# Two input slabs at the head of the load queue, their group sums accumulated in one column, and slab 0 normalised in two halves, in a four-layer expert MLP kernel

## The chip, the cores and the metric

The kernel runs on one core of a Trainium2 chip. The metric is device time in microseconds (us) of one execution, taken as the median of three runs.

## The reference, cut to what matters

The input `x` is (2, 8, 512, 256) in float32. Four residual layers are applied, one after the other; each normalises `x` over groups of channels (the second axis is the channel, so a group is two neighbouring "slabs" of 512 x 256 numbers) and sends it through one two-layer MLP per expert:

```python
def _gn(v, G=4, eps=1e-05):
    g = v.reshape(B_, G, C_ // G, H_, W_)
    m = jnp.mean(g, axis=(2, 3, 4), keepdims=True)
    s = jnp.var(g, axis=(2, 3, 4), keepdims=True)
    return ((g - m) / jnp.sqrt(s + eps)).reshape(v.shape)
...
x = x + mlp0(_gn(x))   # 8 experts, 256 -> 1024 -> 256, gelu, biases in layers 0 and 3
x = x + mlp1(_gn(x))
x = x + mlp2(_gn(x))
x = x + mlp3(_gn(x))
```

So 16 slabs pass through 4 layers, and nothing of a slab can be multiplied before both slabs of its group have been loaded and their mean and variance are known.

## The kernel before, in words

The work is a list of 32 groups `g` (4 layers x 8 experts). A group has J = 2 slabs `j` and K = 8 blocks `k` of 128 hidden units, so 16 tiles; a tile is `hidden(n)` (six products into `hid_ps`) and, three tiles later, `second(n)` (six products into `out_ps`). Every float32 product is made of three: high times high, high times low, low times high, with the operands split into a high part (`_hi`) and a rest (`_lo`). ScalarE makes the high part of the weights (`round_half`) and the gelu, GpSimd the low part of the weights (`lo_part`) and, from the second slab on, the normalised slabs (`normalise`), VectorE the low part of the gelu's result (`low_hidden`), the statistics and the transposes of the slabs. Group 0 takes its tiles slab by slab: all eight blocks of slab 0 come first.

Each engine follows its own list in program order, and semaphores order the engines among themselves. SyncE (SP) issues nearly all loads on one queue, in the order written: slab 0, the first halves of both weights (`load_half(0, 0)`), the biases, slabs 8 and 9 (`load_pair(4)`), the second halves of the weights, and so on. Slab 1 is issued beside it by ScalarE, on its own queue. A slab is four transfers of 128 KB.

The start, up to the first product of `hidden(0)`, is a chain over all engines. VectorE takes the statistics of slab 0 and of slab 1 (`x_statistics`, L496 and L498), transposes slab 0 (`turn_x`, L515), and makes the squared deviations (`x_deviations`, L530 to L541) from the sums over the partitions, which TensorE delivers with one small product (`spread_means`, L399). A second small product (`spread_vars`, L408) sums the deviations; `x_variances` (L550 to L554) makes the variance of it, GpSimd its power -1/2 (`x_deviation`, L318), and then VectorE normalises slab 0 whole, in three instructions (L601, L603, L605). GpSimd's list at the start is: low part of the first half of w1 (L261), L318, low part of the first half of w2 (L261 again), and so on. TensorE's list is: 22 warm-up products (L414), the two small products, two transposes of the biases (L419, L421), 11 more warm-up products (L425), `hidden(0)`. Each of these warm-up products appears in the trace as two instructions.

Of the kernel before, what the change touches and what calls it, by code (L numbers as in the profile page):

```python
# [5 lines left out]
F32 = mybir.dt.float32  # L6
F32R = mybir.dt.float32r
ALU = mybir.AluOpType
# [3 lines left out]
P = 128  # L12
E = 8
J = 2
S = E * J
N = 512
D = 256
F = 1024
C = D // P
K = F // P  # L20
B = 32
T = N // B
Q = P // B
# [7 lines left out]
EPS = 1e-5  # L31
# [28 lines left out]
def conv_layers(nc, x, w1s, b1s, w2s, b2s, out):  # L60

    x_v = x.rearrange("b e (t r) (q d) -> (b e) q r t d", r=B, q=Q)
# [5 lines left out]
    with ctx:  # L68
# [6 lines left out]
        def sem(name):  # L75
            return ctx.enter_context(nc.semaphore(name))

        resid = sb("resid", [P, S, C * N])
        x0 = sb("x0", [P, E, C * N])
# [59 lines left out]
        w1_ready = sem("w1_ready")  # L139
        w2_ready = sem("w2_ready")  # L140
        w2_used = sem("w2_used")
        xn_ready = sem("xn_ready")
        hid_done = sem("hid_done")
        gelu_done = sem("gelu_done")
# [29 lines left out]
        @block.sync  # L174
        def _(sp):
            def load_half(g, h):
                layer, e = divmod(g, E)
                if g > 0:
                    sp.wait_ge(w1_ready, 2 * g - 1 + h)
                sp.dma_start(w1_raw[:, :, h * HALF * P:(h + 1) * HALF * P],  # L180
                             w1_v[layer][e, :, :, h * HALF * P:(h + 1) * HALF * P]).then_inc(w1_loaded[h], 16)
                if g > 0:
                    sp.wait_ge(w2_ready, 2 * g - 1 + h)
                sp.dma_start(w2_raw[:, h * HALF:(h + 1) * HALF, :],
                             w2_v[layer][e, :, h * HALF:(h + 1) * HALF, :]).then_inc(w2_loaded[h], 16)

            def load_slab(pair, i):
                place = stage_of[pair][0]
                for q in range(Q):
                    sp.dma_start(stages[place][q * B:(q + 1) * B, i, :, :],  # L190
                                 x_v[2 * pair + i, q, :, :, :]).then_inc(x_loaded[place][i], 16)

            def load_pair(pair):
                for i in range(2):
                    load_slab(pair, i)

            def store(g, j):
                n = J * (g - E * (LAYERS - 1)) + j
                sp.wait_ge(y_turned, n + 1)
                for q in range(Q):  # L200
                    sp.dma_start(out_v[output_slab(g, j), q, :, :, :],
                                 blocks[q * B:(q + 1) * B, j, :, :]).then_inc(y_stored[j], 16)

            load_slab(0, 0)
            load_half(0, 0)
            for i, b in enumerate(b1s):
                sp.dma_start(b1_rows[i * E * K:(i + 1) * E * K, :],
                             b.rearrange("e (k p) -> (e k) p", p=P)).then_inc(bias_loaded, 16)
            for i, b in enumerate(b2s):
                sp.dma_start(b2_rows[i * E:(i + 1) * E, :], b).then_inc(bias_loaded, 16)  # L210
            load_pair(4)
            load_half(0, 1)

            load_half(1, 0)
            load_half(1, 1)

            sp.wait_ge(x_taken, 2)
            load_pair(1)
            sp.wait_ge(x_taken, 4)
            load_pair(5)  # L220
            load_half(2, 0)
            load_half(2, 1)
            sp.wait_ge(x_taken, 6)
            load_pair(2)
            sp.wait_ge(x_taken, 8)
            load_pair(6)
            load_half(3, 0)
            load_half(3, 1)
            sp.wait_ge(x_taken, 10)
            load_pair(3)  # L230

            sp.wait_ge(xn_ready, 3)
            load_pair(7)
            for g in range(4, G):
                load_half(g, 0)
                if g - 2 >= E * (LAYERS - 1):
                    for j in range(J):
                        store(g - 2, j)
                load_half(g, 1)
            for g in (LAST - 1, LAST):  # L240
                for j in range(J):
                    store(g, j)
            for j in range(J):
                sp.wait_ge(y_stored[j], 16 * Q * E)
# [3 lines left out]
        def _(pool):  # L248
# [9 lines left out]
            def lo_part(g, h, half_of, rounded, ready):  # L258
                raw, hi, lo = half_of(h)
                pool.wait_ge(rounded, 2 * g + h + 1)  # L260
                nc.gpsimd.tensor_tensor(lo, raw, hi.bitcast(F32), ALU.subtract).then_inc(ready, 1)  # L261
# [52 lines left out]
            def x_deviation(job):  # L314
                h0, h1, s0, s1 = X_JOBS[job]
                half, a0, a1 = slice(h0, h1), s0 // 2, s1 // 2
                pool.wait_ge(x_vars, job + 1)
                return nc.gpsimd.tensor_tensor(rstd[:, half, a0:a1], x_var[:, half, a0:a1],  # L318
                                               minus_half[:, half, 0:a1 - a0], ALU.pow)

            lo_part(0, 0, w1_half, w1_rounded, w1_ready)
            x_deviation(0).then_inc(x_norms, 1)
            lo_part(0, 0, w2_half, w2_rounded, w2_ready)
            lo_part(0, 1, w1_half, w1_rounded, w1_ready)
            lo_part(0, 1, w2_half, w2_rounded, w2_ready)
# [32 lines left out]
        def _(pe):  # L358
            def hidden(n):
                g, j, k = TILES[n]  # L360
                if k == 0:
                    pe.wait_ge(xn_ready, J * g + j + 1)
                if k % HALF == 0 and j == 0:
                    pe.wait_ge(w1_ready, 2 * g + k // HALF + 1)
                cols = slice(k * P, (k + 1) * P)
                o = hid_ps[:, n % LAG, :]
                for c in range(C):
                    toks = slice(c * N, (c + 1) * N)
                    hi, lo = xn_hi[:, g % 2, j, toks], xn_lo[:, g % 2, j, toks]
                    nc.tensor.matmul(o, w1_hi[:, c, cols], hi, start=(c == 0), stop=False)  # L370
                    nc.tensor.matmul(o, w1_hi[:, c, cols], lo, start=False, stop=False)  # L371
                    mm = nc.tensor.matmul(o, w1_lo[:, c, cols], hi, start=False, stop=(c == C - 1))  # L372
                mm.then_inc(hid_done, 1)
# [19 lines left out]
            def spread_means(job):  # L393
                h0, h1, s0, s1 = X_JOBS[job]
                n = (h1 - h0) * (s1 - s0)
                at = 256 + 32 * job
                pe.wait_ge(x_stats, X_JOB_STATS[job])
                o = small_ps[:, at:at + n].rearrange("p (h s) -> p h s", h=h1 - h0)
                nc.tensor.matmul(o, spread[:, :], x_mv[:, h0:h1, s0:s1, 0], start=True,  # L399
                                 stop=True).then_inc(means_spread, 1)  # L400

            def spread_vars(job):
                h0, h1, s0, s1 = X_JOBS[job]
                n = (h1 - h0) * (s1 - s0)
                at = 256 + 32 * job + 16
                pe.wait_ge(devs_made, job + 1)
                o = small_ps[:, at:at + n].rearrange("p (h s) -> p h s", h=h1 - h0)
                nc.tensor.matmul(o, spread[:, :], x_dev[:, h0:h1, s0:s1], start=True,  # L408
                                 stop=True).then_inc(vars_spread, 1)
# [2 lines left out]
            pe.wait_ge(ident_set, 2)  # L412
            for _ in range(2 * WARM_UP):
                nc.tensor.matmul(small_ps[:, 0:P], ident, ident, start=True, stop=True)  # L414
            spread_means(0)
            spread_vars(0)
            pe.wait_ge(bias_loaded, 16 * 4)
            n1, n2 = 2 * E * K, 2 * E
            nc.tensor.transpose(bias_ps[:, 0:n1], b1_rows, ident)  # L419
# [27 lines left out]
        def _(act):  # L447
# [14 lines left out]
                act.wait_ge(loaded[h], 16 * (g + 1))  # L462
                nc.scalar.activation(hi, raw, ACT.Copy).then_inc(rounded, 1)  # L463

            for q in range(Q):
                act.dma_start(blocks[q * B:(q + 1) * B, 1, :, :], x_v[1, q, :, :, :]).then_inc(x_loaded[0][1], 16)
            round_half(0, 0, w1_half, w1_loaded, w1_rounded)
            round_half(0, 0, w2_half, w2_loaded, w2_rounded)
            act.wait_ge(bias_ready, 1)
# [22 lines left out]
        def _(dve):  # L492
# [97 lines left out]
            def turn_y(slab, j, c):  # L590
                return nc.vector.transpose(blocks[:, j, :, c:W:C],
                                           resid[:, slab, c * N:(c + 1) * N].rearrange("p (t r) -> p t r", r=B))

            x_statistics(0)
            x_statistics(1)
            turn_x(0)
            x_deviations(0)
            turn_x(1)
            x_variances(0)
            dve.wait_ge(x_norms, 1)  # L600
            nc.vector.tensor_scalar(early, x0[:, 0, :], neg_mean[:, 0, 0:1], rstd[:, 0, 0:1], ALU.add, ALU.mult)  # L601
            dve.drain()
            nc.vector.tensor_copy(xn_hi[:, 0, 0, :], early)  # L603
            dve.drain()
            nc.vector.tensor_tensor(xn_lo[:, 0, 0, :], early, xn_hi[:, 0, 0, :].bitcast(F32),  # L605
                                    ALU.subtract).then_inc(xn_ready, 1)
            n1, n2 = 2 * E * K, 2 * E * C
            dve.wait_ge(bias_turned, 1)
            nc.vector.tensor_copy(b1_cols[:, :], bias_ps[:, 0:n1])
            nc.vector.tensor_copy(b2_cols[:, :], bias_ps[:, n1:n1 + n2]).then_inc(bias_ready, 1)  # L610
            x_statistics(2)
            x_statistics(3)

# [82 lines left out]
```

## Time and profile before

| | |
|---|---|
| median of 3 runs | 1432.31 us (1432.14 to 1433.97) |
| the profiled execution | 1434.23 us, of which 1432.4 us are the span from the first to the last instruction |
| TensorE (PE) busy | 1413.1 us, 99% of the span |
| GpSimd busy | 629.4 us (44%) |
| VectorE busy | 588.1 us (41%) |
| ScalarE busy | 730.5 us (51%) |
| TensorE's mean granted clock | 0.995 of full speed |

The rows below start with the time from the start of the span and the duration, both in us; then come engine, line, operation, tile written and tiles read, and in square brackets how long the engine had been idle before and what ended that. An x and a number count the instructions that a row merges. PE is TensorE's matmul row, DVE VectorE, ACT ScalarE, POOL GpSimd, SPq the sequencer of the load queue.

### The profile page before, as it was taken

How to read it: one execution, taken by the hardware profiler on the slowest of the kernel's cores; microseconds unless marked ns; L12 is line 12 of the kernel's file. 1: busy time of each engine (PE TensorE's matmuls, PEld its weight loads, DVE VectorE, ACT ScalarE, POOL GpSimd, SP SyncE). 2: the span in 40 equal slices, each digit the busy share in tenths (PEclk: the TensorE clock that was granted, in tenths of full speed). 3: DMA queues.
4: the chain of work that ended last, by engine and by line, in shares of the span. 5: the costliest groups of instructions: out<-in, count | busy, mean ns of one | idle time of the engine just before them, and what ended most of it. 6: DMA issues, size and time to landing. Idle time of an engine off the chain costs nothing.

```text
span 1432.4 us, 15954 instructions
## 1 busy us (share of the span) xinstructions
PE 1413.1 (99%) x6229; PEld 1170.2 (82%) x6229; DVE 588.1 (41%) x945; ACT 730.5 (51%) x1156; POOL 629.4 (44%) x401
## 2 busy tenths in 40 slices
PE   7999999999999999999999999999999999999998
PEld 6877888888888888888888888888888888888886
DVE  6756632444433444323444334444334443333443
ACT  3544555555544544545445545445446555555553
POOL 3526254525635354344542545425453473354420
PEclk9999999999999999999999999999999999999999
DMA  7445111111101111111211111111010331332311
GB/s 176 91 89 118 59 31 58 51 38 59 59 30 44 46 59 59 46 44 30 71 48 59 30 51 55 42 59 59 30 59 30 89 87 38 82 88 64 84 30 30
DMA packets 119052, 85.01 MB, mean 59 GB/s; under 512 B 69680, under 2 KB 102592, under 8 KB 118976
## 3 DMA queue, kind: packets, MB, share of 16 engines
q1 hardware_dynamic: 116864, 83.46, 21.3%
q10 hardware_dynamic: 2112, 0.52, 0.3%
q8 instruction: 49, 0.80, 0.2%
q14 instruction: 27, 0.22, 0.1%
HBM read 75.58 MB, written 8.39 MB: 59 GB/s over the span
## 4 chain that ended last, share of the span: by engine, by line
PE 94%; DMA 1%; DVE 1%; ACT 1%; POOLq 1%; POOL 1%; issue 1%; SPq 0%; DVEq 0%; ACTq 0%
PE out_ps L385 16%; PE hid_ps L370 16%; PE out_ps L386 16%; PE out_ps L387 16%; PE hid_ps L372 16%; PE hid_ps L371 16%; DMA blocks<-x 1%; POOL w_lo L261 1%; POOLq L267 0%; SPq L190 0%; ACT w_hi L463 0%; DVE resid L601 0%; ACT hid_ps L458 0%; DVE bn L496 0%; ACT h_hi L457 0%
## 5 line engine op out<-in xcount | busy, mean ns | idle before, releaser
L558 DVE TENSOR_TENSOR h_lo<-hid_ps,h_hi 128x512 fp32r<-128x512 f32 x512 | 353.6, 691 | 803.7 <-ACT hid_ps L458 803.4
L261 POOL TENSOR_TENSOR w_lo<-w_raw,w_hi 128x1024 fp32r<-128x1024 f32 x128 | 309.5, 2423 | 501.4 <-ACT w_hi L463 501.4
L385 PE MATMUL out_ps<-h_hi,w_hi 128*128 128x512 f32 x1024 | 400.0, 391 | 1.3 <-DVE h_lo L558 1.3
L370 PE MATMUL hid_ps<-xn_hi,w_hi 128*128 128x512 f32 x1024 | 399.1, 390 | 1.7 <-DVE xn_lo L605 1.1
L386 PE MATMUL out_ps<-h_lo,w_hi 128*128 128x512 f32 x1024 | 398.9, 390 | 0.0
L372 PE MATMUL hid_ps<-xn_hi,w_lo 128*128 128x512 f32 x1024 | 398.9, 390 | 0.0
L371 PE MATMUL hid_ps<-xn_lo,w_hi 128*128 128x512 f32 x1024 | 398.8, 389 | 0.0
L387 PE MATMUL out_ps<-h_hi,w_lo 128*128 128x512 f32 x1024 | 398.8, 389 | 0.0
L457 ACT ACTIVATE h_hi<-hid_ps,b_cols 128x512 fp32r<-128x512 f32 x256 | 176.7, 690 | 320.6 <-PE hid_ps L372 320.6
L457 ACT ACTIVATE h_hi<-hid_ps 128x512 fp32r<-128x512 f32 x256 | 153.2, 599 | 351.8 <-PE hid_ps L372 351.8
L370 PEld LDWEIGHTS hid_ps<-xn_hi,w_hi 128*128 128x128 f32 x1024 | 192.5, 188 | 42.4 <-DVE xn_lo L605 1.4
L385 PEld LDWEIGHTS out_ps<-h_hi,w_hi 128*128 128x128 f32 x1024 | 192.7, 188 | 42.1 <-DVE h_lo L558 1.3
L387 PEld LDWEIGHTS out_ps<-h_hi,w_lo 128*128 128x128 f32 x1024 | 192.6, 188 | 40.1
L372 PEld LDWEIGHTS hid_ps<-xn_hi,w_lo 128*128 128x128 f32 x1024 | 192.5, 188 | 40.0
L371 PEld LDWEIGHTS hid_ps<-xn_lo,w_hi 128*128 128x128 f32 x1024 | 192.5, 188 | 39.9
L386 PEld LDWEIGHTS out_ps<-h_lo,w_hi 128*128 128x128 f32 x1024 | 192.7, 188 | 39.6
L458 ACT ACTIVATE hid_ps<-hid_ps,b_cols 128x512 f32<-128x512 f32 x256 | 167.3, 654 | 0.0
L275 POOL TENSOR_TENSOR xn_lo<-x_cur,xn_hi 128x1024 fp32r<-128x1024 f32 x63 | 151.5, 2405 | 9.6 <-issue 0.4
L458 ACT ACTIVATE hid_ps<-hid_ps 128x512 f32<-128x512 f32 x256 | 151.9, 593 | 0.0
L463 ACT ACTIVATE w_hi<-w_raw 128x1024 fp32r<-128x1024 f32 x128 | 140.1, 1095 | 6.6 <-DMA w_raw<-w 6.6
L268 POOL TENSOR_SCALAR x_cur<-resid,neg_mean,rstd 128x1024 f32<-128x1024 f32 x56 | 68.1, 1216 | 12.0 <-issue 11.4
L496 DVE BATCH_NORM_STATS2 bn<-resid 128x6 f32<-128x512 f32 x108 | 69.5, 686 | 4.9
(60 smaller groups left out, 313.3 us busy)
## 6 DMA issues: line engine op xcount, KB each, us to landing
w_raw<-w SPq DMA_DIRECT2D x128, 512.0 KB, 4.0
out<-blocks SPq DMA_DIRECT2D x64, 128.0 KB, 2.5
blocks<-x SPq DMA_DIRECT2D x28, 128.0 KB, 4.5
resid<-x SPq DMA_DIRECT2D x24, 128.0 KB, 4.0
x<-x SPq DMA_DIRECT2D x8, 128.0 KB, 4.1
blocks<-x ACTq DMA_DIRECT2D x4, 128.0 KB, 5.1
resid<-b SPq DMA_DIRECT2D x2, 32.0 KB
resid<-b SPq DMA_DIRECT2D x2, 8.0 KB
```

What stands on the lines that cost most here:

```text
L261: nc.gpsimd.tensor_tensor(lo, raw, hi.bitcast(F32), ALU.subtract).then_inc(ready, 1)
L275: nc.gpsimd.tensor_tensor(xn_lo[:, g % 2, j, :], x_cur[:, :], xn_hi[:, g % 2, j, :].bitcast(F32), ALU.subtract).then_inc(xn_ready, 1)
L370: nc.tensor.matmul(o, w1_hi[:, c, cols], hi, start=(c == 0), stop=False)
L371: nc.tensor.matmul(o, w1_hi[:, c, cols], lo, start=False, stop=False)
L372: mm = nc.tensor.matmul(o, w1_lo[:, c, cols], hi, start=False, stop=(c == C - 1))
L385: nc.tensor.matmul(o, w2_hi[:, k, c, :], hi, start=(k == 0), stop=False)
L386: nc.tensor.matmul(o, w2_hi[:, k, c, :], lo, start=False, stop=False)
L387: mm = nc.tensor.matmul(o, w2_lo[:, k, c, :], hi, start=False, stop=(k == K - 1))
L457: nc.scalar.activation(h_hi[:, n % LAG, :], o, GELUS[layer], bias=bias)
L458: nc.scalar.activation(o, o, GELUS[layer], bias=bias).then_inc(gelu_done, 1)
L463: nc.scalar.activation(hi, raw, ACT.Copy).then_inc(rounded, 1)
L558: nc.vector.tensor_tensor(h_lo[:, n % LAG, :], hid_ps[:, n % LAG, :], h_hi[:, n % LAG, :].bitcast(F32), ALU.subtract).then_inc(h_ready, 1)
```

## The change

Six edits, all at the start of the kernel:

- Slab 1 moves from ScalarE's queue to SP's, right behind slab 0 and ahead of the weights. The four small bias loads move from SP's queue to ScalarE's.
- VectorE transposes slab 0 before the statistics of slab 1, not after them.
- The sum over both slabs is made on TensorE: two one-column products into the same column of `small_ps`, one per slab, and likewise for the deviations. VectorE's chain of small instructions gets shorter: three `tensor_scalar` and one copy for the deviations (before: one copy and five `tensor_tensor`), one `tensor_scalar` for the variance (before three instructions).
- The copies of the biases to `b1_cols` and `b2_cols` move ahead of the normalisation of slab 0.
- Slab 0 is normalised in two halves of 512 tokens, each announced on a semaphore of its own, `xn_first`; `hidden(0)` waits for the first half ahead of its first product and for the second ahead of its fourth. The counts of `xn_ready` fall by one.
- GpSimd waits for both halves before it makes the low part of the first half of w2.

```diff
-            load_slab(0, 0)
+            load_pair(0)
             load_half(0, 0)
-            for i, b in enumerate(b1s):
-                sp.dma_start(b1_rows[i * E * K:(i + 1) * E * K, :],
-                             b.rearrange("e (k p) -> (e k) p", p=P)).then_inc(bias_loaded, 16)
-            for i, b in enumerate(b2s):
-                sp.dma_start(b2_rows[i * E:(i + 1) * E, :], b).then_inc(bias_loaded, 16)
             load_pair(4)
             load_half(0, 1)
...
             x_deviation(0).then_inc(x_norms, 1)
+            pool.wait_ge(xn_first, 2)
             lo_part(0, 0, w2_half, w2_rounded, w2_ready)
...
-                if k == 0:
-                    pe.wait_ge(xn_ready, J * g + j + 1)
+                if k == 0 and n > 0:
+                    pe.wait_ge(xn_ready, J * g + j)
...
                 for c in range(C):
+                    if n == 0:
+                        pe.wait_ge(xn_first, c + 1)
...
-            spread_means(0)
-            spread_vars(0)
+            for i in range(2):
+                if i == 0:
+                    pe.wait_ge(x_stats, 1)
+                else:
+                    pe.wait_ge(x_stats, 2)
+                mm = nc.tensor.matmul(small_ps[:, 256:257], spread[:, :], x_mv[:, 0, i, 0:1], start=(i == 0),
+                                      stop=(i == 1))
+            mm.then_inc(means_spread, 1)
+            pe.wait_ge(devs_made, 1)
+            for i in range(2):
+                mm = nc.tensor.matmul(small_ps[:, 272:273], spread[:, :], x_dev[:, 0, i:i + 1], start=(i == 0),
+                                      stop=(i == 1))
+            mm.then_inc(vars_spread, 1)
...
-            for q in range(Q):
-                act.dma_start(blocks[q * B:(q + 1) * B, 1, :, :], x_v[1, q, :, :, :]).then_inc(x_loaded[0][1], 16)
+            for i, b in enumerate(b1s):
+                act.dma_start(b1_rows[i * E * K:(i + 1) * E * K, :],
+                              b.rearrange("e (k p) -> (e k) p", p=P)).then_inc(bias_loaded, 16)
+            for i, b in enumerate(b2s):
+                act.dma_start(b2_rows[i * E:(i + 1) * E, :], b).then_inc(bias_loaded, 16)
...
             x_statistics(0)
+            turn_x(0)
             x_statistics(1)
-            turn_x(0)
-            x_deviations(0)
+
+            nm, v = neg_mean[:, 0, 0:1], x_var[:, 0, 0:1]
+            dve.wait_ge(means_spread, 1)
+            nc.vector.tensor_scalar(x_dev[:, 0, 0:2], x_mv[:, 0, 0:2, 0], small_ps[:, 256:257], 1.0,
+                                    ALU.add, ALU.mult)
+            nc.vector.tensor_copy(nm, small_ps[:, 256:257])
+            dve.drain()
+            for i in range(2):
+                op = nc.vector.tensor_scalar(x_dev[:, 0, i:i + 1], x_dev[:, 0, i:i + 1], x_dev[:, 0, i:i + 1],
+                                             x_mv[:, 0, i, 1:2], ALU.mult, ALU.add)
+            op.then_inc(devs_made, 1)
             turn_x(1)
-            x_variances(0)
-            dve.wait_ge(x_norms, 1)
-            nc.vector.tensor_scalar(early, x0[:, 0, :], neg_mean[:, 0, 0:1], rstd[:, 0, 0:1], ALU.add, ALU.mult)
-            dve.drain()
-            nc.vector.tensor_copy(xn_hi[:, 0, 0, :], early)
-            dve.drain()
-            nc.vector.tensor_tensor(xn_lo[:, 0, 0, :], early, xn_hi[:, 0, 0, :].bitcast(F32),
-                                    ALU.subtract).then_inc(xn_ready, 1)
+            dve.wait_ge(vars_spread, 1)
+            nc.vector.tensor_scalar(v, small_ps[:, 272:273], -1.0, EPS, ALU.mult, ALU.add).then_inc(x_vars, 1)
...
             nc.vector.tensor_copy(b2_cols[:, :], bias_ps[:, n1:n1 + n2]).then_inc(bias_ready, 1)
+
+            dve.wait_ge(x_norms, 1)
+            halves = [slice(c * N, (c + 1) * N) for c in range(C)]
+            for toks in halves:
+                nc.vector.tensor_scalar(early[:, toks], x0[:, 0, toks], nm, rstd[:, 0, 0:1], ALU.add, ALU.mult)
+                dve.drain()
+                nc.vector.tensor_copy(xn_hi[:, 0, 0, toks], early[:, toks])
+                dve.drain()
+                nc.vector.tensor_tensor(xn_lo[:, 0, 0, toks], early[:, toks], xn_hi[:, 0, 0, toks].bitcast(F32),
+                                        ALU.subtract).then_inc(xn_first, 1)
```

## Rows read from the trace of the kernel before

**Rows 1.** Waits of PE, whole span: us in total, times, longest.

```profile
PE small_ps L408 <- DVE x_dev L541: 5.4, 2, 3.4
```

**Rows 2.** The chain that ended last, 21 to 25 us: start, us, what.

```profile
21.70 0.50 PE hid_ps L370
...
22.67 0.23 PE hid_ps L370
...
23.44 1.28 ACT L457
```

**Rows 3.** The timeline, 0 to 22 us.

```profile
2.01 7.74 PE L414 MATMUL small_ps<-resid 128*128 128x128 f32 x44 [2.01 <-POOL resid L253]
...
8.65 1.29 DVE L496 BATCH_NORM_STATS2 bn<-blocks 128x6 f32<-128x512 f32 x2 [8.65 <-DMA blocks<-x]
...
11.36 2.37 POOL L261 TENSOR_TENSOR w_lo<-w_raw,w_hi 128x1024 fp32r<-128x1024 f32 x1 [9.44 <-ACT w_hi L463]
11.67 0.21 DVE L498 BATCH_NORM_AGGREGATE x_mv<-bn 128x2 f32<-128x12 f32 x1
...
11.80 1.25 DVE L515 STREAM_TRANSPOSE x<-blocks 128x512 f32<-128x512 f32 x2
...
11.94 0.38 PE L399 MATMUL small_ps<-x_mv,spread 128*128 128x2 f32 x2 [2.19 <-DVE x_mv L498]
...
14.34 0.59 PE L408 MATMUL small_ps<-x_dev,spread 128*128 128x2 f32 x2 [2.02 <-DVE x_dev L541]
...
15.52 5.06 PE L425 MATMUL hid_ps<-resid 128*128 128x128 f32 x22
...
16.08 0.58 POOL L318 TENSOR_TENSOR rstd<-x_var,minus_half 128x1 f32<-128x1 f32 x1 [2.35 <-DVE x_var L554]
16.63 2.40 POOL L261 TENSOR_TENSOR w_lo<-w_raw,w_hi 128x1024 fp32r<-128x1024 f32 x1
16.70 2.88 DVE L601 TENSOR_SCALAR resid<-x,neg_mean,rstd 128x1024 f32<-128x1024 f32 x1 [0.70 <-POOL rstd L318]
...
19.65 0.69 DVE L603 CAST xn_hi<-resid 128x1024 fp32r<-128x1024 f32 x1
20.42 1.23 DVE L605 TENSOR_TENSOR xn_lo<-resid,xn_hi 128x1024 fp32r<-128x1024 f32 x1
21.56 0.28 DVE L609 COPY b_cols<-out_ps 128x128 f32<-128x128 f32 x1
```

**Rows 4.** Transfers issued at 0.7 and at 2.8 us: KB each, us to landing.

```profile
blocks<-x SPq DMA_DIRECT2D x1, 128.0 KB, 3.3
...
w_raw<-w SPq DMA_DIRECT2D x1, 512.0 KB, 7.4
```

**Rows 5.** The timeline of SP (issue of loads) and POOL.

```profile
6.16 7.50 SPq L190 DMA_DIRECT2D resid<-x  x8
...
74.65 2.43 POOL L261 TENSOR_TENSOR w_lo<-w_raw,w_hi 128x1024 fp32r<-128x1024 f32 x1 [0.39 <-ACT w_hi L463]
...
77.53 5.22 SPq L190 DMA_DIRECT2D blocks<-x  x8
```

**Rows 6.** The timeline around 31 us, POOL and DVE.

```profile
30.37 2.43 POOL L261 TENSOR_TENSOR w_lo<-w_raw,w_hi 128x1024 fp32r<-128x1024 f32 x1 [0.92 <-ACT w_hi L463]
...
30.96 1.93 DVE L535 TENSOR_TENSOR x_dev<-x_mv,neg_mean 128x1 f32<-128x1 f32 x2
```

**Rows 7.** Short stretches: us, busy of PE, PEld, DVE, ACT, POOL; PEclk, DMA, GB/s.

```profile
14.20:14.30 0.10, 0.00 (x0) 0.00 (x0) 0.10 (x2) 0.00 (x0) 0.00 (x0) 0.79 1.36 210
...
21.00:21.10 0.10, 0.00 (x0) 0.00 (x0) 0.10 (x1) 0.00 (x0) 0.00 (x0) 0.58 0.71 92
...
85.75:86.00 0.25, 0.00 (x0) 0.00 (x0) 0.21 (x2) 0.00 (x0) 0.00 (x0) 0.87 1.35 206
...
92.75:93.00 0.25, 0.25 (x3) 0.20 (x2) 0.00 (x0) 0.25 (x1) 0.00 (x0) 0.97 0.00 0
```

More of the change, by code:

```diff
@@ L141, in conv_layers @@
         w2_used = sem("w2_used")
+        xn_first = sem("xn_first")
         xn_ready = sem("xn_ready")
@@ L230, in _ @@
             load_pair(3)
-            sp.wait_ge(xn_ready, 3)
+            sp.wait_ge(xn_ready, 2)
             load_pair(7)
```

## The prediction

> **What bounds the kernel now.** I read the page first, then PE's waits over the whole span, then the chain that ended last, and then the timeline of the first 27 us engine by engine. The page shows TensorE busy for 1413.1 of 1432.4 us (the table above), and the largest entry in its list of waits is 5.4 us in all [rows 1]. From the first product of `hidden(0)` at 21.70 us [rows 2] the kernel is a stream of matmuls which the change does not touch. So it can only move the moment at which that stream begins, and only as much of that as no later wait takes back.
>
> The start is a relay. VectorE waits 8.65 us for slab 0, takes the statistics of both slabs until 11.88 (3.23 us, 1.6 each), transposes slab 0, and makes the deviations; TensorE sums them at 14.34; GpSimd takes the power at 16.08 [rows 3]. Then comes the striking row: L601, a `tensor_scalar` over 1024 columns, takes 2.88 us. GpSimd's low part of w2 started 0.07 us ahead of it and ended at 19.03; L601 ended at 19.58, 0.55 us after that [rows 3]. The next instruction, a cast of the same size, took 0.69. So L601 stood still while GpSimd worked, for about 2.2 us. The last third, L605, ends at 21.65, and PE starts at 21.70.
>
> **The change part by part.**
>
> *Loads.* The first slab transfer landed 3.3 us after its issue at 0.72 [rows 4], so at 4.0, with a second queue beside it. Where eight slab transfers follow each other on SP alone they were issued in 5.22 us, 0.65 each; behind the weights the eight took 7.50, 0.94 each [rows 5]. I take 0.65, since nothing stands ahead of slab 0. Slab 0 (four transfers) is then there at 4.0 + 3 x 0.65 = 6.0 instead of 8.6, slab 1 at 4.0 + 7 x 0.65 = 8.6. The first half of w1 is now the ninth transfer on its queue instead of the fifth, but before it shared the chip's transfers with slab 1; the same bytes are ahead of it. Issued at 2.74 it landed 7.4 later, at 10.1 [rows 4]. I leave it there. At 0.94 a transfer slab 1 would land at 10.6 and w1, 1.5 behind it as before (8.6 to 10.1), at 12.1: two us late. That is the slow bound. Slabs 8 and 9 and the second weight halves stay behind the same number of bytes; they are wanted after `hidden(0)`. The biases, 80 KB, go to a queue of their own and are first wanted near 12 us.
>
> *VectorE up to the variance.* Statistics of slab 0 from 6.05 to 7.65, transpose (1.25) to 8.9, statistics of slab 1 to 10.5. TensorE's small product took 0.38 [rows 3]; its answer is there at 10.95. The first `tensor_scalar` runs at about 11.0. It, the copy and the two one-column `tensor_scalar` take some 0.16, 0.12 and 2 x 0.13, plus the drain: `devs_made` at 11.6 instead of 14.28. Behind them the transpose of slab 1 (1.25) to 12.9 and one `tensor_scalar` to 13.05: the variance is 3 us earlier than 16.0.
>
> *GpSimd.* It reaches the power only after its low part of w1, which ran from 11.36 to 13.73 [rows 3] and depends on w1's landing. So the new binding wait is w1, not the variance: power (0.58) from 13.73 to 14.31, VectorE at 14.35. The variance has 0.7 us to spare. The bias copies (0.28 and about 0.18) moved ahead of the normalisation end at 13.5, under the same low part; without that cover they cost their 0.46. They need the transposed biases, which TensorE finishes at about 12.8 (below).
>
> *Normalisation.* Nothing of GpSimd's runs beside it now. Whole, it needs 0.55 to 0.69, 0.69 and 1.23 [rows 3]. A half has half the columns but the fixed part again: about 0.43, 0.43 and 0.68, with the drains 1.65. First half at 16.0, second at 17.65.
>
> *TensorE.* From the small product of the deviations to the warm-up's start it took 15.52 - 14.34 = 1.18 [rows 3]. Now: 11.65 + 1.18, warm-up from 12.8. The 22 instructions took 5.06 at the lower of the two clocks, 1.2 GHz (granted 0.5 from 14.3 to 21.1 [rows 7]). The 44 of the first warm-up took 7.74 [rows 3]; if the first 22 of them took 5.06 as well, 22 at 2.4 GHz take 2.7 (an estimate). The warm-up ends at 15.5 or, at the lower clock, at 17.9. The clock fell at 14.3 after PE had worked little since 9.75; now PE is working again from 11.65 on, so I take 15.5. Then `hidden(0)` is bound by the halves: its first three products at 16.05, the fourth at 17.7. Before, the fourth started at 22.67 [rows 2]. After a wait the first product takes 0.50 instead of 0.23 [rows 2], so the gain is 22.67 - 17.7 - 0.27 = **4.7 us**.
>
> *What is pushed back.* GpSimd's low part of w2 moves from 16.63 to 17.65, ready at 20.05 instead of 19.03. Queued behind it are the low parts of the second halves, which wait for ScalarE's work after the first gelu anyway. `second(0)`, which reads it, waits for the gelu's table load (at 23.44 before [rows 2], now 18.75), gelu and low part; that took 3.4 us before, so it starts at 22.1: 2 us of cover. SP waits with the next w2 half until 20.05; that one is used some 25 us later. In front of VectorE's first `low_hidden` (now about 21.3) stand the statistics of slabs 8 and 9, 3.2 us from 17.65: they end at 20.9. If slab 9 landed after 19.7 this would start to cost; at the old rate it is there near 17.5.
>
> *Later.* PE's longest wait, 3.4 us for the deviations of a later group [rows 1], stands near 83 to 86 us, where VectorE waits for a slab. That slab is issued at 77.53, right after GpSimd's low part that ends at 77.08 [rows 5], which itself follows ScalarE and PE. So it moves with the stream and should neither grow nor shrink.
>
> The profiled execution took 1434.23 for a span of 1432.4, 1.9 above the median of the runs. Its sum is 1434.2 - 4.7 = 1429.5; for the median 1432.31 - 4.7 = **1427.6**. At the slow bound of the loads GpSimd starts at 13.4, the power ends at 16.35, the second half at 19.7: gain 2.7, 1429.6. With transfers 0.1 us faster each, w1 and with it all behind comes about 0.5 earlier: 1427.1.
>
> **The rivals.**
>
> *The deviations are held up by GpSimd's low part of w1 (0.20, 1430.9).* At 30.96 two one-column instructions, each reading two tiles of SBUF, took 1.93 together and ended as GpSimd's low part did (30.37 to 32.80) [rows 6]; L601 shows the same for a `tensor_scalar`. The new `tensor_scalar` run from 11.0 to 11.6; GpSimd starts at 11.36. If the first is later than that, or a one-column one is held up too, `devs_made` comes at 13.9, warm-up from 15.1 at the lower clock until 20.2, gain 21.70 - 20.25 = 1.45. It decides from 0.35 us of delay of slab 0, or of advance of w1. Against it: the margin, and that these instructions read only one tile. The Trainium skill, SBUF — State Buffer, Who interferes with whom, states that such a `tensor_scalar` can take the port pair shared with GpSimd and that whoever comes second stands still for the whole instruction: L601's row [rows 3] agrees. By that rule the time is the 1430.9 of this rival whenever the first of the new instructions comes second.
>
> *The warm-up runs at the lower clock (0.14, 1429.0).* If the clock falls again near 14 us, the warm-up ends at 17.9, the fourth product is at 18.9, gain 3.8, less some 0.5 for products at the lower clock: 3.3.
>
> *The later stall no longer lowers the clock (0.12, 1424.2).* In the wait near 83 us the clock fell at 85.9 and rose at 92.8 [rows 7]; 6.8 us at half speed cost 3.4. Moved by 4.7 us the same idle stretch may be met differently by the throttle. Nothing in one trace decides it, so it is not in the sum.
>
> *The gain is taken back (0.07, 1432.3).* If the slab behind the wait near 83 us kept its own time, that wait would grow by 4.7. Against it: its issue follows the stream [rows 5].
>
> *Slower (0.05, 1434.3 and above).* The deviations are held up (gain 1.45) and the warm-up ends, at 20.2, before the clock is back. The rise at 21.1 came 0.5 us after the old warm-up's end and 0.6 before `hidden(0)`; one more stretch of 6.8 us at 1.2 GHz from there costs up to 3.4, net +2.0, and a second one up to 5.4. It decides when the low clock lasts 2.9 us into `hidden(0)`.
>
> **How the numbers follow.** The likeliest case keeps 0.42. Its own range is 1427.1 to 1429.6. The range 1424.0 to 1431.3 takes in the stall that keeps its clock and the held deviations and leaves out the last two. 0.2% is 2.9 us, about what a measurement of this kernel can tell (its three runs spread over 1.8). Faster by more than that: 0.42 + 0.14 + 0.12 = 0.68; within: 0.20 + 0.07 = 0.27; slower 0.05.
>
> **What the changed profile would show.** Statistics of slab 0 near 6.0; `devs_made` before 12, with no small VectorE instruction over 0.3 us; GpSimd's first low part still at 11.4; the power right behind it; no normalising instruction over 0.5; the two halves near 16.0 and 17.6; PE's warm-up half as long; the first gelu's table load at 18.7. Wrong would make me: a slab 0 that lands after 7, w1 after 11, a `tensor_scalar` of 2 us, or a wait of PE near 78 us of more than 3.4.

## The result

| | before | after |
|---|---|---|
| median of 21 runs | 1433.50 us (1430.42 to 1435.01) | 1430.75 us (1429.46 to 1432.21) |
| the profiled execution | 1434.23 us, span 1432.4 | 1430.58 us, span 1428.8 |
| start of the first gelu's table load | 23.44 us | 19.44 us |
| TensorE's longest wait in the stream | 3.4 us | 4.6 us |

The ratio is 0.9983, 95% interval 0.9977 to 0.9989: the change is worth 0.17%, 2.4 us by the ratio and 2.75 by the medians. Forecast were 4.7 us and, with a chance of 0.68, a gain of more than 0.2%. The sign was right; the size was not.

The start moved nearly as described. The timeline of the changed kernel (start and duration in us), to be read against [rows 3]:

```profile
0.72 4.14 SPq L191 DMA_DIRECT2D blocks<-x  x8
...
5.83 1.29 DVE L509 BATCH_NORM_STATS2 bn<-blocks 128x6 f32<-128x512 f32 x2 [5.83 <-DMA blocks<-x]
...
9.04 1.29 DVE L509 BATCH_NORM_STATS2 bn<-blocks 128x6 f32<-128x512 f32 x2 [0.47 <-DMA blocks<-x]
...
10.65 1.06 ACT L473 ACTIVATE w_hi<-w_raw 128x1024 fp32r<-128x1024 f32 x1 [6.30 <-DMA w_raw<-w]
...
11.08 0.23 DVE L613 TENSOR_SCALAR x_dev<-x_mv,small_ps 128x2 f32<-128x2 f32 x1 [0.48 <-PE small_ps L419]
...
11.45 0.45 DVE L618 TENSOR_SCALAR x_dev<-x_dev,x_mv 128x1 f32<-128x1 f32 x2
...
11.86 2.37 POOL L257 TENSOR_TENSOR w_lo<-w_raw,w_hi 128x1024 fp32r<-128x1024 f32 x1 [9.94 <-ACT w_hi L473]
...
13.00 4.35 PE L435 MATMUL hid_ps<-resid 128*128 128x128 f32 x22
...
14.19 0.58 POOL L314 TENSOR_TENSOR rstd<-x_var,minus_half 128x1 f32<-128x1 f32 x1
...
14.81 0.55 DVE L632 TENSOR_SCALAR resid<-x,neg_mean,rstd 128x512 f32<-128x512 f32 x1 [1.31 <-POOL rstd L314]
...
17.11 0.47 PE L369 MATMUL hid_ps<-xn_hi,w_hi 128*128 128x512 f32 x1
...
17.65 0.69 DVE L636 TENSOR_TENSOR xn_lo<-resid,xn_hi 128x512 fp32r<-128x512 f32 x1
...
18.39 0.50 PE L369 MATMUL hid_ps<-xn_hi,w_hi 128*128 128x512 f32 x1 [0.35 <-DVE xn_lo L636]
...
19.44 1.28 ACT L467 ACT_TABLE_LOAD   x1 [4.85 <-PE hid_ps L371]
```

Slab 0 is there at 5.8 instead of 8.65, the power follows GpSimd's first low part at once, and the normalising instruction that took 2.88 us beside GpSimd's second low part now takes 0.55 us a half with GpSimd idle. The fourth product of `hidden(0)` ends at 18.89 against 22.90 [rows 2], and ScalarE's table load, the first thing that waits for the whole of `hidden(0)`, is 4.0 us earlier.

Then part of it goes back. TensorE's list of waits, changed kernel (us in total, times, longest):

```profile
PE small_ps L407 <- DVE x_dev L554: 4.6, 1, 4.6
```

It answers to [rows 1], where the later wait took 3.4 of the 5.4. In the timeline it ends at 83.39, and what VectorE waits for is slab 4:

```profile
73.19 6.53 SPq L191 DMA_DIRECT2D blocks<-x  x8
...
80.72 1.29 DVE L509 BATCH_NORM_STATS2 bn<-blocks 128x6 f32<-128x512 f32 x2 [5.38 <-DMA blocks<-x]
...
83.39 0.59 PE L407 MATMUL small_ps<-x_dev,spread 128*128 128x4 f32 x2 [4.62 <-DVE x_dev L554]
```

The first of these loads was issued 4.34 us earlier than before (73.19 against 77.53 [rows 5]), as the stream moved (0.3 more than the start, since TensorE's wait for slab 1's `xn_lo` fell from 0.6 to 0.2 us). But the eight took 6.53 us to issue instead of 5.22, and slab 4 was there only 3.1 us earlier (80.72 against 83.82). The slab, and with it the end of the wait, lost 1.2 us.

In these two executions the stream did not lose all of that. Behind the wait TensorE's granted clock is at the lower of its two levels, 1.2 GHz, for some time: until 92.8 before and until 88.2 in the changed kernel. The 6.5 us behind the end of the wait, before and after (busy time of PE, PEld, DVE, ACT, POOL; then PEclk, DMA, GB/s):

```profile
86.49:92.99 6.50, 6.50 (x17) 5.20 (x18) 3.81 (x7) 0.55 (x1) 0.00 (x0) 0.52 0.74 118
...
83.39:89.89 6.50, 6.50 (x20) 5.23 (x21) 3.80 (x7) 0.97 (x2) 0.00 (x0) 0.63 0.61 98
```

A mean clock of 0.63 instead of 0.52 over 6.5 us gives 0.7 us back (an estimate). So 4.34 - 1.24 + 0.7 = 3.8 us should be left, and the two spans differ by 3.6. The medians differ by only 2.75: the profiled execution of the kernel before lies 0.7 us above its median, that of the changed kernel 0.2 below.

### The profile page after: what moved, and what is told of

It reads as the page before. It is cut to its first block, busy times and chain, and to the rows that moved or that the text cites. A ratio compares the mean times of both kernels' runs of the same rounds, so it can differ in the third digit from the quotient of the medians.

```text
span 1428.8 us, 15959 instructions
## 1 busy us (share of the span) xinstructions
PE 1410.9 (99%) x6233; PEld 1168.6 (82%) x6233; DVE 585.7 (41%) x944; ACT 730.5 (51%) x1156; POOL 629.4 (44%) x401
## 4 chain that ended last, share of the span: by engine, by line
PE 95%; DMA 1%; ACT 1%; POOL 1%; POOLq 1%; DVE 1%; SPq 1%; issue 1%; DVEq 0%; ACTq 0%
PE out_ps L384 16%; PE hid_ps L369 16%; PE out_ps L386 16%; PE out_ps L385 16%; PE hid_ps L371 16%; PE hid_ps L370 16%; DMA blocks<-x 1%; POOL w_lo L257 1%; SPq L191 0%; DMA w_raw<-w 0%; POOLq L263 0%; ACT w_hi L473 0%; ACT hid_ps L468 0%; ACT h_hi L467 0%; POOLq L268 0%
```

## The experiments

Each is the kernel before or the changed one with the edit shown. Intervals are against the kernel before on the same chip (median 1433.54 for the first four, 1433.51 for the others).

**1 and 2. The later wait taken out of both kernels.** In `after` and in `before` the two slabs are loaded ahead of the weights of group 2:

```diff
+            sp.wait_ge(x_taken, 6)
+            load_pair(2)
             load_half(2, 0)
             load_half(2, 1)
-            sp.wait_ge(x_taken, 6)
-            load_pair(2)
```

> The changed kernel with the loads of slabs 4 and 5 issued ahead of the weights of group 2. Theory 1 (the start moved by 4.0 us and the later wait for these slabs, 4.6 us with the lower clock behind it, took more than 1 us of it back): the wait near 79 us is gone, the clock does not fall there, and the time is 6.5 to 8 us below the changed kernel, near 1423.5. Theory 2 (the wait only changes places): TensorE waits about as long for another slab or another weight, and the time stays within 1 us of the changed kernel.

> The kernel before with the loads of slabs 4 and 5 issued ahead of the weights of group 2. With the later wait out of both kernels, the difference to the same edit in the changed kernel is what the start alone is worth. Theory 1 (the start is worth 4.0 us, the later wait hid some of it): the difference is 3.7 to 4.3 us, and this kernel is near 1427.5. Theory 2 (the start itself is worth only the 2.4 to 2.8 us that the medians show, and the profiled execution before was a slow one): the difference is 2.4 to 2.8 us.

Measured: 1423.52 us for the changed kernel with the edit (ratio 0.9935, 0.9923 to 0.9947) and 1427.56 for the kernel before with it (0.9963, 0.9951 to 0.9976), five runs of each. TensorE's busy time and clock from 60 to 100 us, one row each: the changed kernel, the changed kernel with the edit, the kernel before with it (busy time of PE, PEld, DVE, ACT, POOL; then PEclk, DMA, GB/s):

```profile
60.00:100.00 40.00, 35.38 (x147) 28.82 (x146) 19.68 (x40) 17.59 (x28) 8.37 (x5) 0.91 0.46 92
```

```profile
60.00:100.00 40.00, 40.00 (x180) 33.21 (x179) 25.06 (x50) 22.66 (x34) 14.90 (x10) 1.00 0.28 67
```

```profile
60.00:100.00 40.00, 40.00 (x180) 33.17 (x179) 25.81 (x52) 22.56 (x34) 12.27 (x8) 1.00 0.32 79
```

With the edit there is neither an idle microsecond nor a fall of the clock in that stretch, in either kernel. The difference between the two is 1427.56 - 1423.52 = 4.0 us, as theory 1 said: that is what the start is worth. Their profiles agree: the table loads, at 20.01 and 23.65, are 3.6 us apart, and the spans, 1422.1 and 1425.8, are 3.7 apart, so without the later wait the gain of the start reaches the end. The later wait with its low clock costs the kernel before 6.0 us (1433.54 - 1427.56) and the changed one 7.2 (1430.75 - 1423.52). By the medians that wait thus takes 1.2 us more from the changed kernel, which is what is missing from the 4.0. The kernel of experiment 1 also beats both kernels of the case, by 0.65% and 0.5%.

**3. The changed kernel without GpSimd's wait.**

```diff
-            pool.wait_ge(xn_first, 2)
```

> The changed kernel without GpSimd's wait for the normalised slab. If the wait is what frees the normalisation: the first normalising instruction stands still until GpSimd's low part of w2 ends, at about 17.2, its duration is near 2.4 us instead of 0.55, the first gelu's table load comes about 1.8 us later (21.2 instead of 19.4) and the time is 1.5 to 2 us above the changed kernel. If TensorE's warm-up is what sets the start: the table load moves by under 1 us.

Measured: 1433.37 us (1.0002, 0.9993 to 1.0011), 2.6 above the changed kernel: the whole gain is gone. The timeline:

```profile
14.46 2.41 POOL L257 TENSOR_TENSOR w_lo<-w_raw,w_hi 128x1024 fp32r<-128x1024 f32 x1
14.54 2.62 DVE L631 TENSOR_SCALAR resid<-x,neg_mean,rstd 128x512 f32<-128x512 f32 x1 [1.41 <-POOL rstd L314]
...
18.56 0.77 PE L368 MATMUL hid_ps<-xn_hi,w_hi 128*128 128x512 f32 x1 [3.21 <-DVE xn_lo L635]
...
21.93 1.28 ACT L466 ACT_TABLE_LOAD   x1 [8.34 <-PE hid_ps L370]
```

The half of 512 columns takes 2.62 us and ends 0.3 us after GpSimd's low part, which started just ahead of it, and the table load is 2.5 us later. That is more than the 1.8 expected: in this execution TensorE idled for 3.2 us ahead of `hidden(0)`, and its clock fell at 17.6 and came back at 24.4, so that `hidden(0)` ran at 1.2 GHz, 0.43 us from product to product instead of 0.23. Its later wait was longer too, 4.9 us.

**4. The changed kernel with slab 0 normalised whole.** TensorE and GpSimd wait for one count of `xn_first`, and

```diff
-            halves = [slice(c * N, (c + 1) * N) for c in range(C)]
-            for toks in halves:
+            for toks in [slice(0, C * N)]:
```

> The changed kernel with slab 0 normalised whole, in three instructions. By the row lengths the whole takes about 0.8 + 0.7 + 1.2 = 2.9 us from 14.8, so TensorE's first product comes at 17.8 instead of 17.1 and its fourth at 18.7 instead of 18.4: the table load of the first gelu moves by 0.2 to 0.4 us, and the time stays within 0.5 us of the changed kernel. If the halves are worth what the prediction gave them, with the first product at 16.0, 0.7 to 1.5 us are lost.

Measured: 1430.74 us (0.9982, 0.9973 to 0.9991), the same as the changed kernel. The halves are worth nothing that shows in the time.

```profile
14.62 0.81 DVE L631 TENSOR_SCALAR resid<-x,neg_mean,rstd 128x1024 f32<-128x1024 f32 x1 [1.49 <-POOL rstd L314]
...
20.31 1.28 ACT L467 ACT_TABLE_LOAD   x1 [6.62 <-PE hid_ps L371]
```

The whole `tensor_scalar` took 0.81 us where a half takes 0.55, so half the columns save less than a third of it. The table load came 0.9 us later than in the changed kernel, not 0.2 to 0.4: here the clock fell at 18.0, behind the warm-up, and came back at 21.4, so most of `hidden(0)` ran at 1.2 GHz. One profile can't tell the halves from the clock.

**5. The changed kernel with a shorter first warm-up.** Here the question is why the loads of slabs 4 and 5 got slower.

```diff
-            for _ in range(2 * WARM_UP):
+            for _ in range(2 * WARM_UP - 6):
```

> The changed kernel with 16 instead of 22 products in TensorE's first warm-up, 24 instructions fewer in TensorE's list. In the changed kernel a 16 KB load of instructions fell at 76.9 us among the transfers of slab 4, whose last part took 5.8 us to land instead of 4.6, and TensorE waited 4.6 us for it instead of 3.4; in the kernel before it fell at 88.7, after the wait. Theory 1 (this load of instructions lengthens the wait): with fewer instructions ahead of it, it moves about 2.7 us later, into TensorE's wait and so behind the slab; the wait goes back to 3.3 to 3.8 us and the time falls by about 1 us. Theory 2 (the longer transfer comes from the new order of the loads): the wait stays at 4.4 to 4.9 us and the time within 0.5 us.

**6. The kernel before with more instructions in TensorE's list.**

```diff
+            for _ in range(32):
+                pe.wait_ge(ident_set, 2)
             spread_means(0)
             spread_vars(0)
```

> The kernel before with 32 redundant waits, each on a semaphore that has long been reached, in TensorE's list behind the first warm-up, where TensorE idles for 2.2 us. Theory 1 (the load of instructions lengthens the wait): if each wait is an instruction of its own, the load of instructions that fell at 88.7 us comes some 3.6 us of work earlier, near 80.6, among the transfers of slab 4; the wait near 83 us grows from 3.4 to about 4.6 us and the time rises by about 1 us. Theory 2 (the new order of the loads): nothing changes, the wait stays at 3.4.

In both the wait came out as theory 1 has it. The queue named "instruction" (packets, MB, share of 16 engines in the stretch), for the kernel before at 88 to 89 us, then the changed kernel at 76 to 78 us:

```profile
q8 instruction: 1, 0.02, 8.2%
```

```profile
q8 instruction: 1, 0.02, 4.4%
```

and for experiment 5 at 84 to 86 us, and below it that kernel's loads and TensorE's wait in the timeline:

```profile
q8 instruction: 1, 0.02, 4.1%
```

```profile
73.57 5.10 SPq L191 DMA_DIRECT2D blocks<-x  x8
...
82.45 0.39 PE L407 MATMUL small_ps<-x_dev,spread 128*128 128x4 f32 x2 [3.30 <-DVE x_dev L554]
```

and the same two views for experiment 6, at 79 to 81 us:

```profile
q8 instruction: 1, 0.02, 3.0%
```

```profile
77.24 6.19 SPq L190 DMA_DIRECT2D blocks<-x  x8
...
87.31 0.39 PE L408 MATMUL small_ps<-x_dev,spread 128*128 128x4 f32 x2 [4.50 <-DVE x_dev L543]
```

Read as the time of one packet on one of the 16 DMA engines, 8.2% of 16 engines over 1 us is 1.3 us, 4.4% over 2 us is 1.4 and 3.0% is 1.0: about as much as the wait grows by. That the slab waits for its part on that same engine is argued and not shown. What is shown is the place: with this load ahead of the slab's end the wait is 4.4 to 4.9 us, with the load behind it 3.3 to 3.5; removing 24 instructions moved it out of the changed kernel's slab, adding 32 moved it into that of the kernel before. The order of the loads at the start does not decide it, as there are both kinds of kernel on either side. All profiles that have the wait agree:

| kernel | instruction load at | slab 4 taken up at | wait of TensorE | median |
|---|---|---|---|---|
| before | 88.7 | 83.8 | 3.4 | 1433.50 |
| 6: before, more instructions | 79.8 | 84.6 | 4.5 | 1434.39 |
| 8: before, GpSimd waits | 87.2 | 82.3 | 3.5 | 1431.37 |
| after | 76.9 | 80.7 | 4.6 | 1430.75 |
| 3: after, GpSimd does not wait | 80.0 | 83.7 | 4.9 | 1433.37 |
| 4: after, slab 0 whole | 77.5 | 81.2 | 4.4 | 1430.74 |
| 5: after, fewer instructions | 84.8 | 79.8 | 3.3 | 1429.56 |
| 7: after, old loads | 79.2 | 82.9 | 4.7 | 1433.22 |

The times go the same way, 1.2 us down from the changed kernel in experiment 5 (ratio to before 0.9974, 0.9963 to 0.9985) and 0.9 up in experiment 6 (1.0006, 0.9998 to 1.0015). By themselves they would not settle it, as the intervals reach over that of the changed kernel and over 1; the waits in the profiles do. Nor do the times measure the longer wait alone: in both profiles the low clock around the wait lasted 3.4 us (83.5 to 86.9 and 88.1 to 91.5) instead of 6.8, and the mean clock of the 6.5 us behind the wait was 0.74. Against the kernel before that gives experiment 6 back 0.22 x 6.5 = 1.4 us (an estimate), more than the 1.1 by which its wait grew; its span is still 0.5 us longer, partly by a wait of 0.5 us for VectorE's low part at 139.9 that the kernel before does not have.

**7. The changed kernel with the old loads.** `load_pair(0)` becomes `load_slab(0, 0)` again, the biases go back to SP's queue, and ScalarE issues slab 1.

```diff
-            load_pair(0)
+            load_slab(0, 0)
...
+            for q in range(Q):
+                act.dma_start(blocks[q * B:(q + 1) * B, 1, :, :], x_v[1, q, :, :, :]).then_inc(x_loaded[0][1], 16)
```

> The changed kernel with slab 1 back on ScalarE's queue and the biases back on SP's, as before the change. Theory 1 (the loads are part of what moved the start): slab 0 lands at 8.6 instead of 5.8, the statistics of slab 1 end near 13.0 instead of 10.6, the power comes near 16.2 instead of 14.2, the table load of the first gelu near 20.9 to 21.7 instead of 19.4, and 1.3 to 2.2 us are lost. Rival (w1 alone sets the start, and the order of the slabs is hidden behind GpSimd's low part): the table load moves by under 0.5 us.

Measured: 1433.22 us (0.9996, 0.9988 to 1.0005), 2.5 above the changed kernel. Slab 0 lands at 8.1 and the power starts at 15.39:

```profile
8.14 1.29 DVE L511 BATCH_NORM_STATS2 bn<-blocks 128x6 f32<-128x512 f32 x2 [8.14 <-DMA blocks<-x]
...
15.39 0.58 POOL L319 TENSOR_TENSOR rstd<-x_var,minus_half 128x1 f32<-128x1 f32 x1 [2.23 <-DVE x_var L625]
...
21.54 1.28 ACT L472 ACT_TABLE_LOAD   x1 [9.12 <-PE hid_ps L376]
```

Here the power waits for the variance again, not for GpSimd's low part. The loads do carry their share, 2.1 us at the table load.

**8. The kernel before with GpSimd's wait alone.**

```diff
             x_deviation(0).then_inc(x_norms, 1)
+            pool.wait_ge(xn_ready, 1)
```

> The kernel before with nothing but GpSimd's wait: its low part of w2 waits for the normalised slab. The first normalising instruction falls from 2.88 to about 0.8 us, slab 0 is ready at 19.6 instead of 21.65, but TensorE's warm-up runs until 20.6: the table load of the first gelu moves from 23.4 to about 22.4 and the time falls by about 1.0 us. If the wait carried the whole change, it would be 2 us or more.

Measured: 1431.37 us (0.9987, 0.9978 to 0.9996), 2.1 below the kernel before.

```profile
15.54 4.79 PE L426 MATMUL hid_ps<-resid 128*128 128x128 f32 x22
...
16.72 0.81 DVE L602 TENSOR_SCALAR resid<-x,neg_mean,rstd 128x1024 f32<-128x1024 f32 x1 [0.69 <-POOL rstd L318]
...
20.08 0.47 PE L371 MATMUL hid_ps<-xn_hi,w_hi 128*128 128x512 f32 x1
...
21.80 1.28 ACT L458 ACT_TABLE_LOAD   x1 [8.27 <-PE hid_ps L373]
```

`tensor_scalar` falls from 2.88 to 0.81, and the first product starts when the warm-up ends, as expected. The table load is 1.6 us earlier rather than 1.0, since the clock rose at 19.9, ahead of the warm-up's end, and `hidden(0)` could begin at 20.1. By the median, one line thus brings most of what the six edits bring, and reaches the 2 us that stood for "the wait carries the whole change"; in the profile it is 1.6 us at the table load, of the 4.0 of all six, and 1.4 in the span (1431.0 against 1432.4). Its instruction load stays behind the slab, so its later wait does not grow (3.5).

## Why the prediction was right or wrong

**The step that failed** is the one under *Later*: the wait near 83 us "moves with the stream and should neither grow nor shrink". It moves with the stream, since its loads are issued when GpSimd's low part of that stage is done. But it grew by 1.2 us, from 3.4 to 4.6, because the change altered how many instructions stand in TensorE's list, and a load of instructions which had fallen behind the slab now fell into its transfers. Experiments 5 and 6 show this cause from both sides. What it costs in time is less sure: 1.2 us by the medians of experiments 1 and 2 (7.2 - 6.0), about half of that in the two profiles, where the low clock behind the wait ends sooner. The prediction had named a wait of more than 3.4 us there as a sign of being wrong. The rival "the gain is taken back" named the right place and gave it 0.07, but by another mechanism, a slab with its own time.

**The term that was mis-sized** is the start: 4.7 us forecast, 4.0 measured, at the table load and as the difference of experiments 2 and 1 (3.6 at the table loads of those two). In the profile w1 landed in time for ScalarE at 10.65, 0.5 us later than taken over from before. The cost of a half was 0.12 us too small: a `tensor_scalar` of 512 columns takes 0.55, not 0.43, which makes 0.24 for both halves. The two make the 0.7. By the medians the miss of 1.95 us (4.7 against 2.75) is then 0.7 + 1.2.

**What held.** Slab 0 near 6.0 (5.8), the variance well ahead of GpSimd, the power right behind the low part of w1, the bias copies and the shifted low part of w2 hidden: `second(0)` starts at 22.85, 2.0 us after that low part ends.

**The warm-up.** I took it at full clock, ending at 15.5. In the profile the clock fell at 13.2, inside it, and rose at 16.6; it took 4.35 us and the first product started at 17.11, half a microsecond after the first half was ready. In experiments 3 and 4 the clock stayed at 2.4 GHz through it (2.72 us for the 22 instructions in both) and fell behind it. So what I weighed as a rival happens in some executions and not in others, and the second half at 18.34, not the warm-up, still set the end in the changed kernel's profile.

**The held deviations.** The rival did not come about. In the changed kernel that was in part luck: w1 came 0.5 us late, so GpSimd started at 11.86, and the deviations ended at 11.90. One premise was misread: the one-column instructions read two tiles, `x_dev` and `x_mv`, not one. The rule of the Trainium skill that I weighed there (SBUF — State Buffer, Who interferes with whom) is borne out for wide instructions by experiment 3, 2.62 us beside 0.55. For the one-column ones experiment 5 shows no standing still: there they ran from 11.02 for 0.46 us, two of them, while GpSimd's low part ran from 10.98 to 13.35, and took no longer than the 0.45 in the changed kernel:

```profile
10.98 2.37 POOL L257 TENSOR_TENSOR w_lo<-w_raw,w_hi 128x1024 fp32r<-128x1024 f32 x1 [9.06 <-ACT w_hi L473]
11.02 0.46 DVE L618 TENSOR_SCALAR x_dev<-x_dev,x_mv 128x1 f32<-128x1 f32 x2
```

The two-column one met this low part in no profile (in experiment 7 it ran behind it, at 13.22, in the others ahead of it), so nothing shows what it would do beside it.

**A bound.** The lower end of the likeliest range, 1427.1, lets w1 come "about 0.5 earlier" with transfers 0.1 us faster each; for the eight transfers ahead of it that makes 0.8.

**What stays open.** The times outside the profiled executions can't be split stage by stage. That the wait grew by 1.2 us stands in one profile of each kernel; that an average execution loses 1.2 us by it rests on the medians of four kernels, whose runs spread by 2 to 5 us.

## What to carry to other kernels

A gain at the start of a kernel reaches the end only if every later wait moves with it; list the later waits and say for each what its length, not only its place, depends on. A wait on a transfer that stands at the end of a queue is best removed before anything in front of it is tuned: here one reordering of loads was worth 6.0 to 7.2 us, more than the whole start. And where a wide SBUF-to-SBUF instruction of VectorE on the critical path can meet a GpSimd instruction, let GpSimd wait: that alone was worth 2.1 us by the medians, 1.6 at the table load of the profiles.

## What the runs showed of the hardware that I had not expected

- Loads of instructions stand among the transfers of data. In the kernel before, this queue moved 49 packets, 0.80 MB, so one about every 29 us; those near the wait took 1.0 to 1.4 us. One that fell among a slab's transfers went with a wait longer by 1.1 or 1.2 us. Adding 32 instructions some 65 us ahead, or removing 24, moved it by 8.9 and 7.9 us (79.8 against 88.7, 84.8 against 76.9; part of this is the wait itself, which stands ahead of the later ones).
- A `tensor_scalar` with two scalars from SBUF took 0.81 us for 1024 columns and 0.55 for 512, a cast 0.69 and 0.43: about 0.29 and 0.17 us that do not depend on the width (estimates from two widths each).
- The clock of TensorE in the first 25 us differs between executions of nearly the same start: it fell at 11.8, 12.3, 13.2, 17.6 or 18.0 in profiles of the changed kernel and its variants, and came back 3.4 or 6.8 us later. When it fell behind the warm-up, `hidden(0)` itself ran at 1.2 GHz.
